# A gated state-space block with a ternary feed-forward network: the last batch in two halves of time, filling matrix work, the last norm moved, and all side steps placed anew

**Profile.** The page is one execution under the profiler, slowest core; times in us unless marked ns, Lnnn a source line. Parts: engine busy times, 40 slices in busy tenths (PEclk is TensorE's granted clock), DMA queues, the critical chain, the costliest instruction groups (busy, mean ns, idle before and its releaser), DMA issues. The chain is left out here.

```text
span 177.2 us, 2189 instructions
## 1 busy us (share of the span) xinstructions
PE 137.8 (78%) x711; PEld 109.8 (62%) x711; DVE 142.7 (81%) x165; ACT 95.6 (54%) x212; POOL 107.3 (61%) x88
## 2 busy tenths in 40 slices
PE   6998999588373293138689879993987999989992
PEld 2645889354262292036578667892875778858881
DVE  2742999999699999999999999999998899703111
ACT  3547999998999947429751960269132000021110
POOL 4142179767557799999999997467198376040000
PEclk9999999999879579557999999999999999999999
DMA  4930899928706320605170730795400001001001
GB/s 80 301 141 7 270 342 379 321 80 302 236 8 232 117 121 8 218 19 159 78 235 11 233 111 7 180 296 169 129 0 0 2 0 63 0 0 56 3 0 59
DMA packets 9785, 22.04 MB, mean 124 GB/s; under 512 B 1879, under 2 KB 5038, under 8 KB 9774
## 3 DMA queue, kind: packets, MB, share of 16 engines
q1 hardware_dynamic: 9358, 21.76, 38.2%
q10 hardware_dynamic: 416, 0.15, 0.4%
HBM read 20.73 MB, written 1.18 MB: 124 GB/s over the span
## 5 line engine op out<-in xcount | busy, mean ns | idle before, releaser
L336 POOL TENSOR_TENSOR prod<-state,c_rep 128x1024 f32<-128x1024 f32 (+1 forms) x32 | 74.2, 2325 | 35.0 <-DVE state L636 27.6
L636 DVE TENSOR_TENSOR_SCAN state<-decay,ps_db 128x1024 f32<-128x1024 f32 (+1 forms) x34 | 73.2, 2159 | 4.3 <-ACT decay L455 1.3
L455 ACT ACTIVATE decay<-delta,a_neg 128x255 f32<-128x255 f32 x128 | 52.9, 495 | 0.0
L828 PE MATMUL ps_y<-ident,prod 128*128 128x128 f32 x256 | 35.1, 289 | 13.3 <-POOL prod L336 13.2
L893 PE MATMUL ps_w<-z_t,w_up 128*128 128x256 f32 x176 | 42.2, 383 | 3.0 <-ACT z_t L514 1.6
L828 PEld LDWEIGHTS ps_y<-ident,prod 128*128 128x128 f32 x256 | 31.0, 150 | 17.5 <-POOL prod L336 15.7
L893 PEld LDWEIGHTS ps_w<-z_t,w_up 128*128 128x128 f32 x176 | 32.2, 190 | 9.1 <-ACT z_t L514 2.6
L621 DVE TENSOR_TENSOR ps_db<-ps_du,b_rep 128x1024 f32<-128x1024 f32 x30 | 36.8, 1227 | 0.6
L522 ACT ACTIVATE up_tanh<-ps_w 128x256 f32<-128x256 f32 (+1 forms) x24 | 9.2, 381 | 50.4 <-PE ps_w L893 47.9
L909 PE MATMUL ps_w<-w_down,hidden 128*128 128x256 f32 (+1 forms) x96 | 24.4, 385 | 0.5 <-issue 0.5
L692 DVE SCALAR_TENSOR_TENSOR hidden<-up_tanh,ps_w 128x256 f32<-128x256 f32 (+1 forms) x24 | 9.7, 409 | 14.6 <-ACT up_tanh L522 14.5
(11 more groups left out here) (104 smaller groups left out, 127.0 us busy)
## 6 DMA issues: line engine op xcount, KB each, us to landing
c_rep<-c_rows SPq DMA_DIRECT2D x16, 512.0 KB, 4.1
b_rep<-b_rows SPq DMA_DIRECT2D x15, 512.0 KB, 4.8
x_sb<-in_x SPq DMA_DIRECT2D x1, 1024.0 KB, 6.4
out<-x_sb SPq DMA_DIRECT2D x8, 128.0 KB, 1.8
w_up<-in_w1T SPq DMA_DIRECT2D x1, 704.0 KB, 10.8
w_up<-in_w2T SPq DMA_DIRECT2D x1, 640.0 KB, 10.1
w_down<-in_w3T SPq DMA_DIRECT2D x1, 640.0 KB, 13.4
prod<-in_convT SPq DMA_DIRECT2D x1, 512.0 KB, 7.1
```

The source lines that it names most:

```text
L336: nc.gpsimd.tensor_tensor(prod[t % N_PROD][:, states], state[t % N_STATE][:, states], c_rep[(t // EH) % N_REP][:, states], ALU.mult).then_ ...
L455: last = nc.scalar.activation(decay[t % N_DECAY][:, n, 1:L], delta[:, b, e, 1:L], ACT.Exp, scale=a_neg[:, e, NG * g + n:NG * g + n + 1])
L636: last = nc.vector.tensor_tensor_scan(state[t % N_STATE][:].rearrange(flat)[:, at], decay[t % N_DECAY][:].rearrange(flat)[:, at], ps_db[:, ...
L828: last = nc.tensor.matmul(ps_y[:, tb * L + e * P:tb * L + (e + 1) * P], prod[t % N_PROD][:, n, tb * P:(tb + 1) * P], ident[:], start=False ...
```

**Starting point.**

| what | value |
|---|---|
| median of 3 runs | 179.41 us (179.07 to 181.39) |
| profiled execution | 178.98 us, span 177.2 us |
| VectorE busy | 142.7 us (81%) |
| TensorE busy | 137.8 us (78%), mean granted clock 0.942 |
| GpSimd, ScalarE busy | 107.3 us (61%), 95.6 us (54%) |
| 20 to 40 us | PE busy 17.18 of 20, granted clock 1.00; VectorE 19.58 |
| 40 to 60 us | PE busy 9.84 of 20, granted clock 0.86; VectorE 18.17 |
| 60 to 80 us | PE busy 9.35 of 20, granted clock 0.67; VectorE 19.34 |
| 120 to 135 us | PE busy 10.33 of 15, granted clock 1.00; VectorE 14.63 |
| 160 to 170 us | PE busy 10.00 of 10, granted clock 1.00; VectorE 2.47 |

**Reference program.**

```python
def _ssm_forward(hidden_states, z, in_proj_w, conv_w, conv_b, x_proj_w, dt_proj_w, dt_proj_b, A_log, D):
    x = in_proj_w @ hidden_states                       # 256 channels x 256 steps of time
    u = silu(causal_conv4(x, conv_w) + conv_b)
    dt_lo, Bm, Cm = split(x_proj_w @ u)                 # 8, 16, 16 rows
    delta = softplus(dt_proj_w @ dt_lo + dt_proj_b)
    for t in time:                                      # state: 256 channels x 16
        state = state * exp(delta_t * -exp(A_log)) + (delta_t * u_t) * B_t
        y_t = sum(state * C_t, over the 16)
    return transpose((y + D * u) * silu(z))

x = x + tanh(g0) * ssm(ctx, z=layernorm(x))
n = layernorm(x)
x = x + tanh(g1) * ((sigmoid(n @ q(w1).T) * (n @ q(w2).T)) @ q(w3).T)   # q: ternary, 704 hidden
```

**Modification.** The last batch is scanned in two halves of 128 steps, 8 half tiles each, so there are 40 tiles. The first half's last column of each state is kept in `carry` by GpSimd; for the second half VectorE puts it in front of each state's products, with a decay of 0 there, so that the scan begins with it. Jobs of the feed-forward network are now batches 0 to 2 and the two halves of batch 3, with half the columns. In the last job VectorE, not GpSimd, applies the norm. TensorE gets more matmuls of zeros at the start (9 for 5, and 3 + 4 for 4), and 16 at the end of its table. The four tables are new throughout; the rest of the diff, loads and stores of half groups among it, follows from these.

```diff
-NT = NB * TPB
+NT = (NB + 1) * TPB
+NFULL = (NB - 1) * TPB
+JOBS = tuple((b, (0, 1)) for b in range(NB - 1)) + tuple((NB - 1, (h,)) for h in range(KD))
+NJ = len(JOBS)
...
-N_WARM = 5
-N_FILL = 4
+N_WARM = 9
+FILLS = (3, 4)
...
 DVE_PLAN = {
...
-    28: [("hidden", 1, 5), ("hidden", 2, 0)], 30: [("hidden", 2, 1), ("out", 1), ("hidden", 2, 2)],
-    31: [("hidden", 2, 3), ("hidden", 2, 4), ("mix", 3), ("hidden", 2, 5), ("hidden", 3, 0), ("out", 2),
...
+    33: [("hidden", 2, 3)], 34: [("mix", 3)], 35: [("hidden", 2, 4)], 36: [("hidden", 2, 5)],
+    37: [("hidden", 3, 0)], 38: [("hidden", 3, 1)],
+    39: [("hidden", 3, 2), ("out", 2), ("mix", 4), ("hidden", 3, 3), ("hidden", 3, 4), ("last_norm", 0),
+         ("hidden", 3, 5), ("hidden", 4, 0), ("hidden", 4, 1), ("out", 3), ("hidden", 4, 2), ("hidden", 4, 3),
+         ("hidden", 4, 4), ("hidden", 4, 5), ("out", 4)],
...
 PE_PLAN = {
...
+    32: [("up", 2, 3), ("down", 2, 0), ("down", 2, 1), ("down", 2, 2), ("down", 2, 3), ("up", 2, 4), ("up", 2, 5),
+         ("z2_t", 3)],
+    33: [("up", 3, 0)], 35: [("up", 3, 1), ("down", 2, 4), ("down", 2, 5)], 36: [("up", 3, 2)], 38: [("up", 3, 3)],
+    40: [("up", 3, 4), ("down", 3, 0), ("down", 3, 1), ("down", 3, 2), ("up", 3, 5)],
+    41: [("down", 3, 3), ("z2_t", 4), ("down", 3, 4), ("down", 3, 5), ("up", 4, 0), ("up", 4, 1), ("up", 4, 2),
+         ("up", 4, 3), ("up", 4, 4), ("up", 4, 5), ("down", 4, 0), ("down", 4, 1), ("down", 4, 2), ("down", 4, 3),
+         ("down", 4, 4), ("down", 4, 5), ("fill", 16)],
...
+        def batch_of(t):
+            return min(t // TPB, NB - 1)
+        def part(t):
+            return (0, L) if t < NFULL else ((t - NFULL) // TPB * P, P)
+        def blocks_to(j):
+            return sum(len(ts) for _, ts in JOBS[:j + 1])
+        def own_columns(t):
+            return slice(1, P + 1) if t >= NFULL + TPB else slice(0, part(t)[1])
+        def packed(buffer, t):
+            w = own_columns(t).stop
+            flat = buffer if len(buffer.shape) == 2 else buffer.rearrange("p n l -> p (n l)")
+            return flat[:, 0:NG * w].rearrange("p (n l) -> p n l", n=NG)
...
-                nc.gpsimd.tensor_tensor(prod[t % N_PROD][:, states], state[t % N_STATE][:, states],
-                                        c_rep[(t // EH) % N_REP][:, states], ALU.mult).then_inc(prod_done, 1)
+                w = part(t)[1]
+                at = own_columns(t)
+                nc.gpsimd.tensor_tensor(prod[t % N_PROD][:, states, 0:w], packed(state[t % N_STATE][:], t)[:, states, at],
+                                        c_rep[(t // EH) % N_REP][:, states, 0:w], ALU.mult).then_inc(prod_done, 1)
+                if NFULL <= t < NFULL + TPB:
+                    nc.gpsimd.tensor_copy(carry[:, t - NFULL, :], packed(state[t % N_STATE][:], t)[:, :, P - 1]
+                                          ).then_inc(carry_done, 1)
...
+            def norm2(j):
+                b, ts = JOBS[j]
+                c = slice(KD * b + ts[0], KD * b + ts[-1] + 1)
+                pool.wait_ge(mv2_done, blocks_to(j))
                 nc.gpsimd.tensor_scalar(ve2[:, c], mv2[:, c, 1], LN_EPS, 1.0, ALU.add, ALU.mult).then_inc(norm2_step, 1)
-                nc.gpsimd.tensor_scalar(neg2[:, c], mv2[:, c, 0], -1.0, 1.0, ALU.mult, ALU.mult).then_inc(norm2_step, 1)
-                pool.wait_ge(norm2_step, 3 * b + 2)
+                if j < NJ - 1:
+                    nc.gpsimd.tensor_scalar(neg2[:, c], mv2[:, c, 0], -1.0, 1.0, ALU.mult, ALU.mult
+                                            ).then_inc(norm2_step, 1)
+                pool.wait_ge(norm2_step, 3 * j + (2 if j < NJ - 1 else 1))
                 nc.gpsimd.tensor_tensor(rstd2[:, c], ve2[:, c], minus_half[:, c], ALU.pow).then_inc(norm2_step, 1)
-                pool.wait_ge(norm2_step, 3 * b + 3)
-                if b > 0:
-                    pool.wait_ge(z2_t_done, b)
-                for t in range(KD):
+                if j == NJ - 1:
+                    return
+                pool.wait_ge(norm2_step, 3 * j + 3)
...
                     act.wait_ge(scan_done, t - N_DECAY + 1)
+                if t >= NFULL and (t - NFULL) % TPB < N_DECAY:
+                    act.wait_ge(zeros_ready, 1)
+                    nc.scalar.activation(packed(decay[t % N_DECAY][:], t)[:, :, 0], zeros[:, 0:NG], ACT.Copy)
                 for n in range(NG):
-                    last = nc.scalar.activation(decay[t % N_DECAY][:, n, 1:L], delta[:, b, e, 1:L], ACT.Exp,
+                    last = nc.scalar.activation(packed(decay[t % N_DECAY][:], t)[:, n, 1:last_column(t)],
+                                                delta[:, b, e, max(c0, 1):c0 + w], ACT.Exp,
                                                 scale=a_neg[:, e, NG * g + n:NG * g + n + 1])
...
+                    out = packed(ps_db[:], t)
+                    if t >= NFULL + TPB:
+                        dve.wait_ge(carry_done, t - NFULL - TPB + 1)
+                        nc.vector.tensor_copy(out[:, :, 0], carry[:, t - NFULL - TPB, :])
                     last = nc.vector.tensor_tensor(
-                        ps_db[:].rearrange("p (n l) -> p n l", n=NG),
-                        ps_du[:, None, e * L:(e + 1) * L].to_broadcast([P, NG, L]),
-                        b_rep[grp % N_REP][:], ALU.mult)
+                        out[:, :, own_columns(t)],
+                        ps_du[:, None, e * L + c0:e * L + c0 + w].to_broadcast([P, NG, w]),
...
+                size = NG * last_column(t)
                 for q in range(1 if whole else 2):
-                    at = slice(0, 2 * QW) if whole else slice(q * QW, (q + 1) * QW)
+                    at = slice(0, size) if whole else slice(q * size // 2, (q + 1) * size // 2)
...
+            def last_norm():
+                j = NJ - 1
+                b, ts = JOBS[j]
+                dve.wait_ge(z2_t_done, j)
+                dve.wait_ge(norm2_step, 3 * j + 2)
+                for t in ts:
+                    c = slice(KD * b + t, KD * b + t + 1)
+                    nc.vector.tensor_scalar(z2_sb[:, t, :], x1_sb[:, j % 2, t, :], mv2[:, KD * b + t, 0:1],
+                                            rstd2[:, c], ALU.subtract, ALU.mult).then_inc(z2_done, 1)
...
+            def keep_warm(n):
+                for i in range(n):
+                    nc.tensor.matmul(ps_db[:, 0:QW], zeros[:, 0:P], zeros[:], start=True, stop=True)
...
+                keep_warm(FILLS[0])
...
-                for i in range(N_FILL):
-                    nc.tensor.matmul(ps_db[:, 0:QW], zeros[:, 0:P], zeros[:], start=True, stop=True)
+                keep_warm(FILLS[1])
...
-                b, e = t // TPB, t % EH
+                b, e = batch_of(t), t % EH
+                blocks = range(KD) if t < NFULL else ((t - NFULL) // TPB,)
...
                 for n in range(NG):
-                    for tb in range(KD):
+                    for i, tb in enumerate(blocks):
                         last = nc.tensor.matmul(ps_y[:, tb * L + e * P:tb * L + (e + 1) * P],
-                                                prod[t % N_PROD][:, n, tb * P:(tb + 1) * P], ident[:],
-                                                start=False, stop=(t % TPB == TPB - 1 and n == NG - 1 and tb == KD - 1),
+                                                prod[t % N_PROD][:, n, i * P:(i + 1) * P], ident[:],
+                                                start=False,
+                                                stop=(t % TPB == TPB - 1 and n == NG - 1 and tb == blocks[-1]),
                                                 is_transpose=True, skip_group_check=True)
                 last.then_inc(sum_done, 1)
...
+                    elif what == "fill":
+                        pe.wait_ge(scan_done, NT)
+                        keep_warm(b)
...
                             for kd in range(KD):
-                                last = nc.tensor.matmul(bank(k % 2)[:, where], w_up[:, kd, at:at + P],
-                                                        z2_t[:, kd, :], start=(j == 0 and kd == 0),
+                                last = nc.tensor.matmul(bank(k % 2)[:, where][:, cs], w_up[:, kd, at:at + P],
+                                                        z2_t[:, kd, cs], start=(j == 0 and kd == 0),
...
+                                pe.wait_ge(out_done, blocks_to(b - 1))
+                        for t in ts:
                             last = nc.tensor.matmul(bank(2)[:, t * L:(t + 1) * L],
                                                     hidden[0:rows, b % 2, h, t * P:(t + 1) * P],
-                                                    w_down[0:rows, h, :], start=(h == 0 and t == 0),
-                                                    stop=(h == HC - 1 and t == KD - 1), skip_group_check=True)
+                                                    w_down[0:rows, h, :], start=(h == 0 and t == ts[0]),
+                                                    stop=(h == HC - 1 and t == ts[-1]), skip_group_check=True)
```

(123 more changed lines are left out.)

45 lines of the change are left out of this document (26 added, 19 removed), and 4 rows, old and new, of the table PE_PLAN.

**Effect.** Run time went down by 4.6%.

The changed kernel took 172.47 us (median; 170.49 to 173.59) against 179.75 us (179.07 to 181.39) for the kernel before beside it: a ratio of 0.954 with a 95% interval of 0.944 to 0.964. The ratios compare fast runs alone, without those counted as slow, so they differ a little from the quotient of two medians, here 0.960. It is faster, and 0.1 us under the range that was forecast. The profiled execution took 172.8 us with a span of 171.0 us, for 178.98 and 177.2 us before.

A forecast was written before the change was run, and what follows sets the result against it. VectorE was taken to bound the kernel up to the last scan, the matrix engine behind it; -10.4 us in the tail and +6.2 before it gave -4.2, so 175.2 us, range 172.6 to 178.2.

The forecast's parts named there:

- A start taken as fixed: Ahead of the first scan: the prediction's sum had no term for any change there.
- The scans: VectorE up to the last scan's end: added work, less a smaller gap, ends it some 6.2 us later, about 156.4 us.
- A pair of half tiles: VectorE's scans: two half tiles with carry copy take 4.1 us against 3.65 for a full tile; eight pairs add 3.9.
- The mix of the first half: VectorE: the third job's mix, about 1.5 us at half width, moves in front of the last scan.
- five hidden steps: VectorE: five more hidden steps, about 1.5 us by estimate, move in front of the last scan.
- the 0.7 that was allowed: VectorE's 1.33 us idle gap for a decay: it may give back about 0.7 us.
- The tail: From the last scan's end to the span's end: 16.6 us instead of 27.0, a change of -10.4 us.
- up to the last up products: Tail's first part: 1.6 us for last product, leftover steps and sums, 1.5 for mix, 2.5 for norm, transpose and copy.
- the up and down products: Tail's matrix work for half a batch: last up and down take 7.7 us with a small gap.
- behind them: Tail's last part: 3.3 us for output, store and end, which the 16 filling matmuls may set.
- The other side: Half-busy TensorE lowers the clock; with a GpSimd stall, 4 to 5 us lost, 179.6 us; held possible, not likely.

**Why the prediction was right on the main mechanism and too small in size.**

The main cause of the gain is the split of the last batch. Behind the last scan the kernel is bound by the matrix engine, and with the split only half a batch's up and down products are left there: 8.0 us for 15.1. The tail, from the last scan's end to the span's end, fell from 26.99 to 17.74 us, and the scans, from the first scan's start to the last scan's end, grew from 131.55 to 136.35.

The profiles part the 6.2 us between the two spans (177.2 and 171.0 us) among the pieces of the change:

| piece | us | read from |
|---|---|---|
| the split, with the tables behind the first batch | -3.64 | scans and tail of the kernel with these alone: 154.90 for 158.54 |
| the new places of the early steps | -1.6 | scans 136.35 for 137.93 with the early steps in their old places |
| the last norm on VectorE | -0.4 | last scan's end to the transpose: 4.43 for 4.84 |
| the 16 zero matmuls at the end | +1.1 | tail 17.74 for 16.59 without them |
| an earlier first scan | -1.75 | 16.91 for 18.66 us |

So the split is the largest piece, with over half of the gain. With the split and these tables alone the kernel took 173.47 us for 178.9 (ratio 0.967, 0.948 to 0.985), but an earlier start (15.40 us) was a part of that too.

Forecast were 175.2 us and a change of -4.2 us: -10.4 in the tail and +6.2 up to the last scan's end. Measured were 172.47 us and -7.3. Term by term:

- **A start taken as fixed: the step that failed.** The sum began at the first scan and had no term for what lies ahead of it; the zero matmuls at the front (16 in all there, for 9) were in the diff and were not priced. In the two profiles first compared the first scan starts 1.75 us earlier, and in a second profile of the changed kernel 2.57 (16.09 for 18.66 us). What the front zeros do is shown against none: without them the changed kernel took 174.08 us against 171.2 beside it, and its first scan started 3.1 us later, with scans and tail alike, so there the start was passed on to the end in full. What the new front brings over the old one is not settled: with the old 9 zeros in the changed kernel, two later profiles started as early as 15.06 and 15.40 us; and the new front put into the kernel before changed the time by a ratio of 0.999 (0.994 to 1.004), though ten spans of 175.2 to 176.6 us against mostly 176.9 to 177.6 point to about 1 us.
- **The scans: +4.8 instead of +6.2.** A pair of half tiles was put at 4.1 us. Consecutive half tiles come about 2.05 us apart in the first half (scans starting at 122.61 and 124.66) and about 2.0 in the second (149.82 and 151.99, with a hidden step of about 0.2 us between), so eight pairs add 3.2 us rather than 3.9. The mix of the first half took 1.47 us and five hidden steps about 1.3, near the forecast. The waits shrank from about 2.4 us (1.33 for a decay, 0.58 and 0.46 late) to 1.0 (0.54 and 0.46), twice the 0.7 that was allowed. Together that is about 4.6 of the 4.8. With the early steps in their old places the scans took 137.9 us, against 135.4 to 136.4 in five profiles with the new places; the 1.33 us wait for a decay was back, and there was another of 1.12 us for a tanh, in a stretch with a lower granted clock (0.54 from 70 to 78 us, for 1.00).
- **The tail: 17.7 instead of 16.6.** Three small misses add up: 5.9 us up to the last up products for 5.6, 8.0 for 7.7 in the up and down products, and 3.8 for 3.3 behind them. The last is the 16 zero matmuls, which run for 3.56 us, longer than output and store; without them 2.6 us passed there, and the tail was 16.59. The prediction named them as what may set the end, and put the end too low for that.
- **The last norm on VectorE** had no term of its own; it gave 0.4 us.
- **The other side.** A fall of the granted clock in the tail was held for possible, not likely. It did not come: TensorE was 97% busy under the second half's scans (17.77 of 18.30 us) and granted 1.00 there and to the end. Products of batch 2 and of the first half stand in its table there.

The misses of scans and tail nearly cancel, which is luck: together they came to -4.45 us in the first pair of profiles, where the forecast said -4.2. So the forecast missed by the start, 1.75 us in that pair; the rest of the 7.3 us is that the median of the kernel before lay 0.8 us above its profiled run (179.75 for 178.98), and that of the changed kernel 0.3 below (172.47 for 172.8). Beside later runs, on one chip, the kernel before took 178.9 us and the changed kernel 171.2. The changed kernel's profile from there gives the same 7.7 us against the profile of the kernel before: 5.13 in scans and tail and 2.57 in the start.

**What to carry to other kernels.**

When the work behind the last step of a recurrence cannot be hidden, think of cutting the last batch in two along the recurrence. Here the gain was 10.0 us of exposed work, and the price 6.4 us: the fixed part of twice as many small operations on the engine that paces the scans, and the first half's side steps that moved between them. Sum the whole path, the stretch ahead of the first step included, and before a difference of starts between two profiles is believed, read the same stretch in other executions. Queue nothing behind the last needed result that outlasts its store: here 16 matmuls of zeros, 3.56 us, set the end and cost 1.1 us.

**What the runs showed of the hardware.**

TensorE's start is not the same from one execution to the next. With identical instructions at the front (5 + 4 zero matmuls) four projections took 1.07 us at 8.5 us in one profile, and 1.91 us at 11.0 us in another, where they became fast only at about 13 us; with 9 + 7 zeros four profiles were fast by about 5 to 7 us, and with none the projections at 12.9 us still took 2.08. The Trainium skill, "TensorE: Matmul & The Clock Gate", section "What's actually happening", says that the point of the change varies between runs, by 500 ns either way. That it varies the traces show, but by far more in this front with its gaps: about 5.5 us in one and 13 us in another with the same zeros. The same section puts the cost at under 1% of a typical kernel's span; here the first scan started 3.1 us later without front zeros, 1.8% of that span of 172.6 us, because a chain of small projections ahead of everything runs on it.

The granted clock in the stretches does not show this: it reads 1.00 (2.4 GHz) from 0 to 14 us in the kernel before, in the changed kernel and without front zeros alike, while the same four projections take 1.07 us in one of them and about 2 us in the others. The lengths of like instructions had to be read instead.
